# Second layer's attention scores in 32-row strips

**Profiler page.** One profiled execution on the slowest core, in us unless ns is written; L12 is line 12 of the kernel. 1 busy time (PEld: TensorE's weight loads), 2 busy tenths in 40 slices (PEclk: granted clock), 3 DMA queues, 4 the chain that ended last, 5 costly groups with the idle time before them and its releaser, 6 DMA issues.

```text
span 407.1 us, 8440 instructions; the slowest of 8 cores (403.9 to 407.1 us)
## 1 busy us (share of the span) xinstructions
PE 371.4 (91%) x2978; PEld 215.9 (53%) x2978; DVE 307.6 (76%) x735; ACT 279.0 (69%) x637; POOL 144.4 (35%) x183
## 2 busy tenths in 40 slices
PE   5579999999999999986997799899999989999995
PEld 5426667666667767753654334223333325566663
DVE  1876888888888898888668988998787703666665
ACT  1135889999987889875755665667767685566552
POOL 3680400044533355393055067210000003555651
PEclk9676999999999999999899999999999999999999
DMA  7204455544544353323000000000000000000000
GB/s 226 90 2 96 103 135 133 131 111 124 116 98 110 88 108 77 80 46 71 2 1 2 0 2 0 2 0 0 2 2 0 2 0 2 2 0 24 6 2 26
DMA packets 14921, 20.57 MB, mean 51 GB/s; under 512 B 2720, under 2 KB 9120, under 8 KB 14880
## 3 DMA queue, kind: packets, MB, share of 16 engines
q1 hardware_dynamic: 14592, 18.99, 19.6%
q10 hardware_dynamic: 288, 1.05, 1.0%
HBM read 7.71 MB, written 0.52 MB: 20 GB/s over the span
## 4 chain that ended last, share of the span: by engine, by line
PE 71%; DVE 21%; ACT 4%; issue 2%; DMA 2%; DVEq 0%; ACTq 0%
PE psum L1010 11%; PE psum L728 8%; PE psum L746 8%; PE psum L758 7%; DVE at_neg_max L1752 6%; PE psum L1564 6%; PE psum L1538 5%; PE psum L1021 5%; PE psum L692 5%; PE psum L1551 4%; DVE at_prob L925 3%; PE psum L706 3%; PE psum L771 2%; DMA x<-in_L_attn_x 2%; ACT at_prob L834 2%
## 5 line engine op out<-in xcount | busy, mean ns | idle before, releaser
L1752 DVE TENSOR_REDUCE at_neg_max<-psum 128x1 f32<-128x512 f32 x128 | 83.4, 684 | 15.7 <-PE psum L1538 15.6
L834 ACT ACTIVATE at_prob<-psum,at_neg_max 128x512 f32<-128x512 f32 (+3 forms) x128 | 65.8, 527 | 28.1 <-DVE at_neg_max L915 28.1
L1703 ACT ACTIVATE at_probT<-psum 128x1024 f32<-128x1024 f32 x64 | 62.6, 1022 | 28.4 <-PE psum L1551 28.0
L915 DVE TENSOR_REDUCE at_neg_max<-psum 128x1 f32<-128x512 f32 (+3 forms) x128 | 54.2, 481 | 10.0 <-PE psum L730 9.8
L1538 PE MATMUL psum<-keys,qT 128*128 128x512 f16 x128 | 46.8, 384 | 8.4 <-DVE at_neg_max L1752 7.3
L1077 POOL TENSOR_TENSOR hidden_lo<-product,hidden_hi 128x512 f16<-128x512 f32 x33 | 37.6, 1158 | 39.5 <-ACT hidden_hi L1066 39.2
L728 PE MATMUL psum<-at_key,at_query 128*128 128x128 f16 (+7 forms) x256 | 48.8, 312 | 3.0 <-DVE at_key L901 3.0
L925 DVE TENSOR_SCALAR at_prob<-at_prob,at_inv_total 128x128 f32<-128x128 f32 (+3 forms) x128 | 47.3, 432 | 1.1
L845 ACT ACTIVATE at_probT<-psum 128x512 f32<-128x512 f32 (+3 forms) x128 | 45.9, 464 | 0.2
L746 PE MATMUL psum<-ident,at_prob 128*128 128x128 f32 x320 | 42.5, 281 | 2.5 <-DVE at_prob L925 2.3
L1551 PE MATMUL psum<-at_qmT,keys 128*128 128x512 f16 x128 | 37.8, 380 | 2.1 <-ACT at_qmT L1670 1.1
(11 more groups left out here) (240 smaller groups left out, 803.2 us busy)
## 6 DMA issues: line engine op xcount, KB each, us to landing
at_key<-at_halves SPq DMA_DIRECT2D x60, 128.0 KB, 2.4
at_query<-at_halves SPq DMA_DIRECT2D x60, 64.0 KB, 2.0
loaded_moe<-in_moe SPq DMA_DIRECT2D x4, 512.0 KB, 4.4
loaded_qk<-in_qk ACTq DMA_DIRECT2D x2, 512.0 KB, 7.2
loaded_moe_down<-in_moe_down SPq DMA_DIRECT2D x2, 512.0 KB, 6.2
keys<-in_keys SPq DMA_DIRECT2D x4, 256.0 KB, 3.2
x<-in_L_attn_x SPq DMA_DIRECT2D x2, 256.0 KB, 9.1
loaded_v<-in_v SPq DMA_DIRECT2D x1, 512.0 KB, 11.3
```

What stands on the lines that cost most here:

```text
L834: op = act.activation(self.prob[j][i][:, :], self.place[i], ACT.Exp, bias=self.neg_max[j][:, i:i + 1], accum_out=self.total[j][:, i:i + 1])
L915: op = dve.tensor_reduce(self.neg_max[j][:, i:i + 1], self.place[i], AX_X, ALU.max, negate=True)
L1703: act.activation(self.probT[group % 2][:, s, 2 * half:2 * half + 2, :].rearrange("p k t -> p (k t)"), self.s_bank[half], ACT.Exp, scale=RO ...
L1752: dve.tensor_reduce(self.neg_max[group % 2][:, t, s:s + 1], self.max_bank[n % 2], AX_X, ALU.max, negate=True).then_inc(self.max_done, 1)
```

**Old kernel.**

- time, median of 3 runs: 409.38 us (408.54 to 409.86)
- the profiled execution's own time: 409.27 us
- its span on the slowest core: 407.1 us (cores: 403.9 to 407.1)
- TensorE busy: 371.4 us, 91% of the span
- VectorE busy: 307.6 us, 76%
- ScalarE busy: 279.0 us, 69%
- mean granted TensorE clock, slowest core: 0.971 of full speed
- last chain, shares of the span: TensorE 71%, VectorE 21%, ScalarE 4%

**Reference program.**

```python
q = (x @ Wq.T).reshape(B, T, H, Dh).transpose(0, 2, 1, 3)
v = (x @ Wv.T).reshape(B, T, H, Dh).transpose(0, 2, 1, 3)
q = q * cos[None, None] + _rotate_half(q) * sin[None, None]
k_pos = cos + _rotate_half(jnp.ones((T, Dh), dtype=x.dtype)) * sin
sim = jnp.einsum('bhid,jd->bhij', q, k_pos) * scale
attn = jax.nn.softmax(sim, axis=-1)
out = jnp.einsum('bhij,bhjd->bhid', attn, v)
return out.transpose(0, 2, 1, 3).reshape(B, T, D) @ Wo.T + bo
```

**Modification.**

`scores` contracts over the 32 rows of its head alone. Its two blocks are no longer two key blocks of one head but the same key block of two neighbouring heads (except in group 0, where a step stays with one head). `max_scores` contracts over the 32 rows of its head too, and outside group 0 takes the two heads of a pair in turns. ScalarE writes its two blocks to the places of two heads. `take_pair` waits for fewer scores before it overwrites the queries' rows.

```diff
@@ -1522,11 +1522,19 @@
+    def max_block(self, group, k):
+
+        if group == 0:
+            return divmod(k, NB)
+        pair, k = divmod(k, 2 * NB)
+        return 2 * pair + k % 2, k // 2
+
     def max_scores(self, pe, n):
 
         group, k = divmod(n, MAXIMA)
         b, g = divmod(group, NG)
-        s, t = divmod(k, NB)
+        s, t = self.max_block(group, k)
+        rows = slice(s * STRIP, (s + 1) * STRIP)
         if k == 0:
...
         wait(pe, self.max_done, n - 1)
-        pe.matmul(self.max_bank[n % 2], self.qT[:, g, t * P:(t + 1) * P], self.c.keys[:, s, 0, :],
+        pe.matmul(self.max_bank[n % 2], self.qT[rows, g, t * P:(t + 1) * P], self.c.keys[rows, s, 0, :],
                   start=True, stop=True).then_inc(self.max_scored, 1)
+
+    def blocks(self, group, s, half):
+
+        if group == 0:
+            return [(s, 2 * half + n) for n in range(2)]
+        return [(s // 2 * 2 + n, s % 2 * 2 + half) for n in range(2)]
...
         wait(pe, self.exp_done, 2 * GH * group + 2 * s + half - 1)
-        for n in range(2):
-            key = 2 * half + n
-            mm = pe.matmul(self.s_bank[half][:, n * SEQ:(n + 1) * SEQ], self.c.keys[:, s, 1, key * P:(key + 1) * P],
-                           self.qmT[group % 2][:, :], start=True, stop=True)
+        for n, (head, key) in enumerate(self.blocks(group, s, half)):
+            rows = slice(head * STRIP, (head + 1) * STRIP)
+            mm = pe.matmul(self.s_bank[half][:, n * SEQ:(n + 1) * SEQ], self.c.keys[rows, head, 1, key * P:(key + 1) * P],
+                           self.qmT[group % 2][rows, :], start=True, stop=True)
         mm.then_inc(self.scored, 1)
@@ -1689,7 +1703,7 @@
-        wait(act, self.scored, 2 * GH * group + GH if pair else 2 * GH * (group - 1))
+        wait(act, self.scored, 2 * GH * (group - 1))
@@ -1700,8 +1714,11 @@
-        act.activation(self.probT[group % 2][:, s, 2 * half:2 * half + 2, :].rearrange("p k t -> p (k t)"),
-                       self.s_bank[half], ACT.Exp, scale=ROT_SCALE).then_inc(self.exp_done, 1)
+        (head, key), (last, _) = self.blocks(group, s, half)
+        probT = self.probT[group % 2]
+        out = probT[:, head, key:key + 2, :] if head == last else probT[:, head:last + 1, key, :]
+        act.activation(out, self.s_bank[half].rearrange("p (n t) -> p n t", n=2), ACT.Exp, scale=ROT_SCALE
+                       ).then_inc(self.exp_done, 1)
```

**Predicted.** VectorE was taken to bound most steps up to about 280 us, TensorE after; 4 us from some 13 later steps and 1.5 to 2 from 16 earlier, sum 5.8 us, gave 403.6 us, range 399.5 to 407.6.

**After the run.** Run time went up by 6.4%.

| | before | after |
|---|---|---|
| time, median | 409.62 us (4 runs) | 437.62 us (4 runs) |
| ratio of undisturbed runs | | 1.0638 (95%: 1.0562 to 1.0715) |
| span of the profiled execution | 407.1 us (cores: 403.9 to 407.1) | 436.0 us (cores: 422.8 to 436.0) |
| mean granted TensorE clock of the cores | 0.971 to 0.979 | 0.871 to 0.911 |

The forecast was 403.6 us, and the kernel became 6.4% slower. One more run of each kernel, at 432.8 and 450.8 us, had the cores of one die disturbed; the ratio leaves both out.

The account below looks back on a forecast made before the run.

Parts of the forecast that it names:

- Two blocks side by side: Score blocks on different array rows: two cost about 0.32 us, not 0.43, or 0.21 with weights hidden; 0.2 to 0.4 a step.
- After 280 us TensorE sets the pace: From 280 to 325 us some 13 steps of 3.42 us are bound by TensorE; 0.3 us less each gives 4 us.
- A step of four maxima needs 3.05 us of VectorE: Cap on the gain: four maxima with gaps 2.9 us, with sums 3.05, so a 3.42 us step loses at most about 0.4.
- A maximum beside a score block may give 0.1 us more: Extra gain per step if a maximum's matmul overlaps a score block of another strip: 0.1 us.
- The strongest way to end slower: 32-row matmuls do not overlap, each weight load dearer, say 0.03 us for 256: 413 us; slower in all had chance 0.05.

**Why the prediction was wrong.**

The prediction was 403.6 us (399.5 to 407.6), with a chance of 0.05 for slower, and the kernel takes 437.62 us, 1.0638 times what it took.

**The main cause: TensorE's clock fell to half in the second layer's attention, because the score matmuls use 32 of the array's 128 rows.** The mean granted clock of the cores went from 0.971 to 0.979 down to 0.871 to 0.911. With the order of the change but 128 rows in every matmul, and the old wait of the queries' copy, the kernel took 0.9975 of before (0.9941 to 1.0009), at a clock of 0.975 or more. With the old order and the old wait, but all score matmuls over 32 rows and none beside another (each maximum in the strip of its step's score blocks), it took 477.98 us, and a core had half the clock from 220 to 284 us without a break, while TensorE was busy for at least 3.48 us of every 4. So it is the rows and not the idle time that overlap leaves. At half the clock the values' matmuls, which the change does not touch, take 1.86 us in place of 1.0, and a step 5.95 in place of 3.72. The prediction's sum had no term for the clock, and this is the step that failed: it took every matmul's time from rows at a full clock and put a change of the clock at nothing, without a reason. Two steps at a full clock take 7.05 us and took 6.86, and the two ahead of them 6.89 and 6.78. At 0.11 to 0.19 us for each two of some 28 steps that would be 1.5 to 2.7 us, by my estimate, of the 28.9 us by which the slowest core's span grew; that the rest is the clock's follows from leaving out the others and was not measured by itself. The Trainium skill says ("TensorE: Matmul & The Clock Gate", Part 1, on the HAM clock gate) that the clock follows how busy TensorE has been. By the measurement, busy time alone doesn't decide it: with the score matmuls over 32 rows the clock stayed at 0.50 in slices of 4 us in which TensorE was busy for 4.00. Whether it is the number of rows itself or something that goes with it was not tried.

**Two blocks side by side cost 0.32 us in place of 0.43, and 0.21 if the weights are hidden too: right, at its better end.** At a full clock both blocks lie within 0.39 us, where before two took 0.59 from the start of the first to the end of the last. "TensorEngine Tiling (Array Packing)" of the Trainium skill, in its overview, says that the array can work as several smaller ones at once, and the trace agrees.

**After 280 us TensorE sets the pace, so that 0.3 us less for it in each of 13 steps gives 4 us: wrong.** This is why no gain is seen even where the clock is full. With only the score blocks over 32 rows and side by side, and the maxima over 128 rows, the four cores that kept a clock of 0.969 or more ended at 403.0 to 406.1 us, and those of before at 403.9 to 407.1. The timeline of before shows the loop (start us, us, engine, line, operation, count, and in brackets how long the engine stood idle before it and for what). Line 1538, after the change 1546, is the maxima's matmul, 1564 (1578) the values and 1551 (1565) the score blocks; `at_neg_max` is VectorE's maximum.

```profile
301.87 2.52 DVE L1752 TENSOR_REDUCE at_neg_max<-psum 128x1 f32<-128x512 f32 x4 [0.69 <-PE psum L1538]
...
303.27 0.38 PE L1538 MATMUL psum<-keys,qT 128*128 128x512 f16 x1
...
303.58 1.06 PE L1564 MATMUL psum<-at_probT,val 128*32 128x512 f32 x8
...
305.01 2.64 DVE L1752 TENSOR_REDUCE at_neg_max<-psum 128x1 f32<-128x512 f32 x4 [0.63 <-PE psum L1538]
```

and that of after, full clock:

```profile
338.08 2.54 DVE L1769 TENSOR_REDUCE at_neg_max<-psum 128x1 f32<-128x512 f32 x4 [0.94 <-PE psum L1546]
...
338.82 0.39 PE L1546 MATMUL psum<-keys,qT 32*128 32x512 f16 x1 [0.44 <-DVE at_neg_max L1769]
338.83 0.39 PE L1565 MATMUL psum<-at_qmT,keys 32*128 32x512 f16 x2
...
339.51 0.37 PE L1546 MATMUL psum<-keys,qT 32*128 32x512 f16 x1 [0.29 <-DVE at_neg_max L1769]
339.81 1.06 PE L1578 MATMUL psum<-at_probT,val 128*32 128x512 f32 x8
...
341.23 0.69 DVE L1769 TENSOR_REDUCE at_neg_max<-psum 128x1 f32<-128x512 f32 x1 [0.62 <-PE psum L1546]
```

Four maxima in a row take VectorE 2.52 us. The last of a step can be given out only when VectorE has taken the second before it, as there are two banks for maxima. Then come the values, 1.0 us, and the next maximum, and VectorE stands for 0.63 us. From one run of maxima to the next it is 305.01 - 301.87 = 3.14 us before and 341.23 - 338.08 = 3.15 after. In these steps the score blocks lie in the time in which TensorE would wait for VectorE anyway: done sooner, they only make its wait longer (0.44 and 0.29 us ahead of the maxima after). The chain of waits put 0.43 us on pairs of blocks because, before, TensorE and VectorE came to the next maximum almost together. I read a near tie as TensorE's sole limit. The chain of before even goes through VectorE in every second step of that stretch (at 301.87, 308.62 and 315.50 us), and holds one pair of blocks there and not two:

```profile
301.87 0.70 DVE at_neg_max L1752
```

In the steps with a small job of TensorE's between the first two maxima there is something to gain, but there the changes of form take it: from the first maximum to the second, over four transposes of fp32, it is 0.66 us before (304.58 to 305.24) and 0.90 after (340.81 to 341.71).

**A step of four maxima needs 3.05 us of VectorE, so it can lose 0.4 us at most: too generous.** It counted VectorE's own time, and left out that the two banks run dry during the values: with those 0.63 us a step takes 3.14 us, and has nothing to lose by faster score blocks.

**"A maximum beside a score block may give 0.1 us more": they do overlap** (338.82 and 338.83 us), with no gain in time for the same reason. Against it stands what the forecast didn't have: a change between 32-row and 128-row matmuls takes 0.10 us. It was measured between maxima and score blocks, where only one of the two uses 32 rows. In the change both use 32, and a change of form comes around the small jobs: of two steps at a full clock one has such a job, and they took 7.05 us together and 6.86 before.

**The strongest way to end slower, a dearer weight load for 413 us: not what happened.** From 240 to 300 us the score blocks' loads take 101 ns and took 98. The rival that came true, the clock, was not on the list.

**What to carry to other kernels.**

When matmuls over 128 rows are cut to strips, look at the granted clock and not only at the matmuls' own time: here it fell to half for every matmul around them, those left as they were too, and that cost far more than the overlap could give. Look in the timeline whether the engine that would be relieved was followed by a wait in which the saved time vanishes; a chain of waits names one of two that end together. If strips are used, keep matmuls of one form together, since each change between 32 and 128 rows took 0.10 us here, and two of them took all of the 0.21 us that the overlap of a pair gave.

**What the runs showed of the hardware.**

- Matmuls over different strips of 32 rows run wholly side by side: a maximum and two score blocks started within 0.01 us of each other and all lay within 0.4 us; matmuls of 512 columns over 128 rows take 0.21 to 0.22 us each, one behind the other.
- The granted clock was 0.50 in slices where TensorE was busy for 4.00 of 4 us, with its score matmuls over 32 rows, and 1.00 in a slice where it was busy for 2.40 us, with matmuls over 128.
- From a 128-row matmul of 512 columns to a 32-row one, or back, it takes 0.31 to 0.33 us from start to start, and 0.22 between two of 128 rows.
- The granted clock differs from core to core in one run with the same program: 0.934 to 0.973 with only the score blocks paired, 0.791 to 0.872 with all in one strip. As the slowest core counts, a clock that falls on some cores costs in full.
